# Element 1's q and k leave the opening of a two-layer transformer kernel for GpSimd, the first heads are stacked first, and TensorE is given idle products

**Profiler page.** How to read it: one execution, slowest core, us unless ns; L and a number is a source line. 1 busy time by engine, 2 the same in 40 slices (tenths; PEclk the granted TensorE clock), 3 DMA queues, 4 the chain that set the end, 5 groups by cost and what they waited for, 6 DMA issues and landing times.

```text
span 827.3 us, 17395 instructions
## 1 busy us (share of the span) xinstructions
PE 704.2 (85%) x6966; PEld 277.4 (34%) x6973; DVE 683.0 (83%) x1183; ACT 577.8 (70%) x1129; POOL 141.3 (17%) x279
## 2 busy tenths in 40 slices
PE   4858899989998887898669999999999999986376
PEld 4523334433333443444221222222222222324365
DVE  5598797788778656997699999999999999785764
ACT  1342777777777658788338999998998988885260
POOL 6223000000000215343340000000000000023130
PEclk9975999999999999999578999999999999999587
DMA  9690012101100000004540011010102000000001
GB/s 284 207 268 29 4 42 42 43 4 41 41 4 3 3 1 1 0 2 171 97 154 3 20 23 40 4 40 4 41 2 41 3 2 4 3 1 2 1 1 51
DMA packets 25548, 35.66 MB, mean 43 GB/s; under 512 B 5705, under 2 KB 12580, under 8 KB 25124
## 3 DMA queue, kind: packets, MB, share of 16 engines
q1 hardware_dynamic: 25468, 34.55, 15.4%
HBM read 20.52 MB, written 14.02 MB: 42 GB/s over the span
## 4 chain that ended last, share of the span: by engine, by line
PE 44%; DVE 36%; ACT 9%; issue 5%; POOL 3%; DMA 1%; SPq 0%; POOLq 0%; DVEq 0%; ACTq 0%
PE ps L1491 15%; DVE nmax L1112 13%; PE ps L1460 10%; DVE nmax_far L1112 10%; PE ps L1431 6%; ACT probs L837 4%; PE ps L1400 2%; DVE nmax_far L1115 2%; ACT OS L826 1%; DVE bn L999 1%; DMA X<-x_in 1%; POOL rstd L566 1%; PE ps L1473 1%; PE ps L1515 1%; PE ps L2170 1%
## 5 line engine op out<-in xcount | busy, mean ns | idle before, releaser
L837 ACT ACTIVATE probs<-ps 128x512 f32<-128x512 f32 (+1 forms) x832 | 438.1, 580 | 118.1 <-PE ps L1460 64.9
L1112 DVE TENSOR_REDUCE nmax<-ps 128x2 f32<-128x1024 f32 (+1 forms) x224 | 266.4, 1201 | 12.8 <-PE ps L1431 7.7
L1491 PE MATMUL ps<-probs,Vx 128*9 128x256 f32 x3328 | 250.5, 377 | 9.7 <-ACT OS L826 7.6
L1112 DVE TENSOR_REDUCE nmax_far<-ps 128x2 f32<-128x1024 f32 (+1 forms) x160 | 190.9, 1193 | 8.1 <-PE ps L1431 6.9
L1431 PE MATMUL ps<-TK,TQ 48*128 48x512 bf16 (+3 forms) x896 | 164.1, 378 | 33.2 <-DVE nmax L1112 15.6
L1460 PE MATMUL ps<-TQ,TK 51*128 51x512 bf16 (+3 forms) x896 | 161.7, 369 | 5.7 <-ACT probs L837 1.8
L1460 PEld LDWEIGHTS ps<-TQ,TK 51*128 51x128 bf16 x896 | 41.3, 93 | 167.2 <-ACT probs L837 151.4
L1491 PEld LDWEIGHTS ps<-probs,Vx 128*9 128x9 f32 x3328 | 51.8, 88 | 125.2 <-issue 66.4
L615 POOL TENSOR_TENSOR nmax<-nmax,zeros 128x16 bf16<-128x16 f32 x32 | 7.0, 220 | 466.4 <-DVE nmax L1120 405.3
L1431 PEld LDWEIGHTS ps<-TK,TQ 48*128 48x128 bf16 x896 | 43.0, 95 | 76.3 <-DVE nmax L1112 35.6
L1440 PE MATMUL ps<-half_bf 64*128 64x128 bf16 (+2 forms) x384 | 28.6, 227 | 0.0
(11 more groups left out here) (240 smaller groups left out, 791.5 us busy)
## 6 DMA issues: line engine op xcount, KB each, us to landing
stack<-arena SPq DMA_DIRECT2D x8, 768.0 KB, 4.1
TQ<-stack SPq DMA_DIRECT2D x32, 192.0 KB, 3.6
TK<-stack SPq DMA_DIRECT2D x32, 192.0 KB, 4.7
stack<-arena SPq DMA_DIRECT2D x8, 512.0 KB, 4.6
stack<-arena SPq DMA_DIRECT2D x8, 256.0 KB, 2.3
arena<-down_in SPq DMA_DIRECT2D x1, 1536.0 KB, 7.2
X<-x_in SPq DMA_DIRECT2D x2, 512.0 KB, 6.5
TMP<-rope_in SPq DMA_DIRECT2D x1, 1024.0 KB, 10.5
```

Of the source, the lines that this page charges most:

```text
L837: act.activation(probs[:, s % 2, j, 0:width], ps[:, second_bank(L, n, s, j), 0:width], ACT.Exp, scale=SCALE).then_inc(exps, 1)
L1112: dve.tensor_reduce(dst[:, :, pairs[0]], ps[:, at:at + 2, 0:keys], AX.X, ALU.max, negate=True)\
L1491: ins = pe.matmul(ps[32 * j:32 * j + VW, VALUE_BANK, q0:q1], Vx[:, n, kt, j, :], probs[:, s % 2, j, off:off + q1 - q0], start=(first and p ...
```

**Old kernel.**

| what | value |
| --- | --- |
| median of 3 runs | 830.98 us (830.77 to 831.71) |
| profiled execution, its own time | 829.08 us |
| its span | 827.3 us |
| busy share of the span: PE, DVE, ACT, POOL | 85%, 83%, 70%, 17% |
| the chain that ended last: PE, DVE, ACT, issue, POOL | 44%, 36%, 9%, 5%, 3% |
| ACT, L813, one bf16 part of 128x1024 | 1057 ns, 8 of them |
| TK from the stack, 192 KB | 4.7 us from issue to landing (median of 32) |

**Computes.**

```python
q_lat = (x @ Wq_down).reshape(b, t, H, L)          # the same for k and v
q = concat([q_lat @ Wq_up_c, rope(q_lat @ Wq_up_e)])
scores = einsum('bhqd,bhkd->bhqk', q, k) / sqrt(8)
att = softmax(where(causal, scores, -inf))         # then x V, @ Wc; norms and residual
...                                                # experts; second attention, without a mask
sel = top_64(x @ w_router)                         # per element; attention and ffn on 64 rows
out = x with the selected rows replaced by the block's result
```

**Change tried.**

- The opening: ACT copies the raw products of element 1's q and k (w 2 and 3) from PSUM to `full` and `rest`; POOL multiplies them by the rope tables and adds them. DVE no longer turns them, and takes over the subtraction of the first part for w 0 and 1 from POOL. The bf16 parts of w 2 and 3 are made on ACT after steps 1, 3, 8 and 9 of group 0; their subtractions move to POOL among the maxima of groups 0 and 1; their stack is written while group 1 runs.
- The stack of element 0 is written for heads 0 to 3 first and loaded (q on SP's queue, k on ACT's), then for heads 4 to 15.
- On PE, w 2's product goes ahead of element 0's values; w 3's product and element 1's values move among group 0's jobs (two halves of the product ahead of jobs 8 and 10, four quarters of the values ahead of jobs 14 to 17).
- `warm(o, count)` runs `count` products of the bf16 identity into a bank that is not in use, results never read: in the opening, twice ahead of each of group 0's jobs that has no other work put before it, and at eleven places of the tail.

```diff
...
 XN_AT, GATE_AT = 6, 8
-LAST_PARTS_AT = (4, 8)
+FIRST_PARTS_AT = {1: (2, 0), 3: (3, 0), 8: (2, 1), 9: (3, 1)}
...
+BESIDE_FIRST0 = {("k", 0): 8, ("k", 1): 10, ("v", 0): 14, ("v", 1): 15, ("v", 2): 16, ("v", 3): 17}
...
+        def load_side(queue, L, n, side):
+            rows = stack_d[L][side, G * n:G * (n + 1)].rearrange("(r e) d i t -> e (d i) r t", e=2)
+            for e in range(2):
+                queue.dma_start((TQ, TK)[side][64 * e:64 * e + STACK, n % BUFS, :, :], rows[e])\
+                    .then_inc(sem(f"loaded{L}{n % BUFS}"), 16)
...
-            def stack(L, w, k):
+            def stack(L, w, k, heads):
                 step = at[1] - at[0] if len(at) > 1 else 1
-                rows = stack_d[L][side, H * b:H * (b + 1)].rearrange("h d i t -> (h d) i t")
+                rows = stack_d[L][side, H * b + heads.start:H * b + heads.stop].rearrange("h d i t -> (h d) i t")
+                src = parts[4 * L + w][DH * heads.start:DH * heads.stop, k, :]
                 sp.dma_start(rows[:, at[0]:at[-1] + 1:step, :],
-                             parts[4 * L + w][:, k, :].unsqueeze(1).to_broadcast([P, len(at), T]))\
+                             src.unsqueeze(1).to_broadcast([DH * len(heads), len(at), T]))\
-            def restack(L, b, split=range(3)):
+            def restack(L, b, split=range(3), heads=range(H)):
                 for part in split:
-                    stack(L, q, part)
-                    stack(L, k, part)
-            def load(L, n):
-                for side, dst in ((0, TQ), (1, TK)):
-                    rows = stack_d[L][side, G * n:G * (n + 1)].rearrange("(r e) d i t -> e (d i) r t", e=2)
-                    for e in range(2):
-                        sp.dma_start(dst[64 * e:64 * e + STACK, n % BUFS, :, :], rows[e])\
-                            .then_inc(sem(f"loaded{L}{n % BUFS}"), 16)
+                    stack(L, q, part, heads)
+                    stack(L, k, part, heads)
+            def load(L, n, sides=range(2)):
+                for side in sides:
+                    load_side(sp, L, n, side)
...
                     sp.wait_ge(sem("pool_const"), POOL_CONSTS)
-                restack(L, 0)
+                restack(L, 0, heads=range(G))
                 sp.wait_ge(sem(f"stacked{L}0"), 96)
-                for n in range(BUFS):
+                load(L, 0, range(1 if L == 0 else 2))
+                restack(L, 0, heads=range(G, H))
+                sp.wait_ge(sem(f"stacked{L}0"), 192)
+                for n in range(1, BUFS):
-                restack(L, 1, range(2))
+                if L:
+                    restack(L, 1, range(2))
                 place_max(L, 0, 0)
-                restack(L, 1, range(2, 3))
-                if L == 0:
+                if L:
+                    restack(L, 1, range(2, 3))
+                else:
...
                         load(L, n + 2)
+                    if L == 0 and n == 1:
+                        restack(L, 1)
...
                             .then_inc(step, 1)
-                        if L == 0 and n == 0 and qh == 1:
+                        if L == 0 and (n, qh) == (0, 0):
+                            rope_add(2)
+                            rope_mults(3)
+                        if L == 0 and (n, qh) == (0, 1):
+                            rope_add(3)
+                        if L == 0 and (n, qh) == (1, 0):
+                            split(0, 2)
+                            split(0, 3)
+                        if L == 0 and (n, qh) == (1, 1):
+                            first_last_part(2)
+                            first_last_part(3)
...
             pool.wait_ge(sem("pool_const"), POOL_CONSTS)
-            for w in range(4):
-                split(0, w)
+            def rope_mults(w):
+                pool.wait_ge(sem("raw"), w - 1)
+                pool.tensor_tensor(full[:, w % 2, :], full[:, w % 2, :], rope[:, 0, :], ALU.mult)\
+                    .then_inc(sem("rotated_b"), 1)
+                pool.tensor_tensor(rest[:, w % 2, :], rest[:, w % 2, :], rope[:, 1, :], ALU.mult)\
+                    .then_inc(sem("rotated_b"), 1)
+            def rope_add(w):
+                pool.wait_ge(sem("rotated_b"), 2 * w - 2)
+                pool.tensor_tensor(full[:, w % 2, :], full[:, w % 2, :], rest[:, w % 2, :], ALU.add)\
+                    .then_inc(sem("qk_full0"), 1)
+            def first_last_part(w):
+                pool.wait_ge(sem("part1_0"), w + 1)
+                pool.tensor_tensor(parts[w][:, 2, :], rest[:, w % 2, :], parts[w][:, 1, :], ALU.subtract)\
+                    .then_inc(sem("split_done0"), 1)
...
+            rope_mults(2)
...
                                            ACT.Exp, scale=SCALE).then_inc(exps, 1)
+                        if L == 0 and n == 0 and s in FIRST_PARTS_AT:
+                            part(0, *FIRST_PARTS_AT[s])
...
             part(0, 0, 0)
+            to_xnT("ln0", LN0_BANK, range(2, CHUNKS))
+            part(0, 1, 0)
             part(0, 0, 1)
-            part(0, 1, 0)
-            to_xnT("ln0", LN0_BANK, range(2, CHUNKS))
             part(0, 1, 1)
+            def raw(w):
+                act.wait_ge(sem("qk_ps0"), w + 1)
+                act.wait_ge(sem("split_done0"), w - 1)
+                act.activation(full[:, w % 2, :], bank(QK_BANK[0][w], 2), ACT.Copy)
+                act.activation(rest[:, w % 2, :], bank(QK_BANK[0][w] + 2, 2), ACT.Copy).then_inc(sem("raw"), 1)
+            raw(2)
+            act.wait_ge(sem("stacked00"), 96)
+            load_side(act, 0, 0, 1)
             for ins in values(0, 0, V_BANK[0][0]):
-                ins.then_inc(sem("v_done0"), 1)
-            part(0, 2, 0)
-            part(0, 3, 0)
-            part(0, 2, 1)
-            part(0, 3, 1)
-            act.wait_ge(sem("v_ps0"), 2)
-            for ins in values(0, 1, V_BANK[0][1]):
...
             act.activation(FF["mask_bf"], FF["mask2"], ACT.Copy).then_inc(sem("moe_bf"), 1)
+            raw(3)
+            act.wait_ge(sem("v_ps0"), 2)
+            for ins in values(0, 1, V_BANK[0][1]):
+                ins.then_inc(sem("v_done0"), 1)
...
                 dve.wait_ge(sem("qk_ps0"), w + 1)
-                if w >= 2:
-                    dve.wait_ge(sem("split_done0"), w - 1)
...
             dve.tensor_copy(wv[0][:, :], bank(0)[:, 0:P]).then_inc(sem("folded"), 1)
+            for w in range(2):
+                dve.wait_ge(sem("part0_0"), w + 1)
+                dve.tensor_tensor(rest[:, w, :], full[:, w, :], parts[w][:, 0, :], ALU.subtract)\
+                    .then_inc(sem("rest_0"), 1)
             last_part(0, 1)
-            rotate(2)
-            rotate(3)
-            def beside_first0(jj):
-                for w, at in ((2, LAST_PARTS_AT[0]), (3, LAST_PARTS_AT[1])):
-                    if jj == at:
-                        last_part(0, w)
...
-            attend(0, PLANS[0], beside_first0, route_before, lambda: route_first(1, range(4, ROUTE_STEPS)))
+            attend(0, PLANS[0], lambda jj: None, route_before, lambda: route_first(1, range(4, ROUTE_STEPS)))
...
         def _(pe):
+            def warm(o, count):
+                blocks = o.shape[-1] // P
+                for _ in range(count):
+                    pe.matmul(o.rearrange("p (h k) -> p h k", h=blocks), ident_bf[:, :],
+                              ident_bf[:, :].unsqueeze(1).to_broadcast([P, blocks, P]), start=True, stop=True,
+                              skip_group_check=True)
...
                     at, keys, masked = plan.bank_of(what), plan.keys(jj), plan.on_diagonal(jj)
+                    if L == 0 and n == 0 and jj not in BESIDE_FIRST0.values():
+                        warm(bank(at), 2)
...
-                for name, value in (qk_full(L, 3), values_done(L, 1)):
+                for name, value in (qk_full(L, 3) if L else ("raw", 2), values_done(L, 1)):
...
+            pe.wait_ge(sem("act_const"), 1)
+            warm(bank(7), 8)
...
                                     ups2[:, :, 2 * side:2 * side + 2, :], start=True, stop=True)
-                ins.then_inc(sem("folded_ps"), 1)
+                    if h == H // 2 - 1:
+                        ins.then_inc(sem("folded_ps"), 1)
+                    if h % 2:
+                        warm(bank(7), 1)
+            warm(bank(7), 7)
...
-            pe.wait_ge(sem("folded"), 2)
-            values(0, 0, V_BANK[0][0]).then_inc(sem("v_ps0"), 1)
+            pe.wait_ge(sem("folded"), 2)
+            values(0, 0, V_BANK[0][0]).then_inc(sem("v_ps0"), 1)
+            pe.wait_ge(sem("act_const"), 2)
+            warm(bank(2), 8)
             pe.wait_ge(sem("v_done0"), 4)
-            q_or_k(0, 3, QK_BANK[0][3]).then_inc(sem("qk_ps0"), 1)
-            pe.wait_ge(sem("qk_full0"), 3)
-            values(0, 1, V_BANK[0][1]).then_inc(sem("v_ps0"), 1)
-            pe.wait_ge(sem("act_const"), 2)
-            pe.wait_ge(sem("qk_full0"), 4)
-            attend(0, PLANS[0], lambda jj: None)
+            def beside_first0(jj):
```

(37 more changed lines are left out.)

**After the run.** The edit saved 0.84% of the run time.

The changed kernel takes 821.22 us (median of 8 runs, 820.15 to 824.43) against 830.66 us for the kernel before (median of 8, 826.43 to 831.71). The ratio is 0.9916, 95% interval 0.9893 to 0.9940. The profiled execution took 820.77 us, span 819.0, against a span of 827.3 before: 8.3 us less.

The account below looks back on a forecast made before the run. The prediction took the kernel to be bound by DVE up to 74 us. Savings of 5 (earlier jobs) + 0.5 (second products) + 5 (tail) = 10.5 us gave 820.5 us, 8 times in 10 between 814 and 826.5.

Parts of the forecast that it names:

- 5.5 us of its 10.5 into the opening: Opening through group 0: jobs start 5 us earlier, and group 0's second products gain a net 0.5 us.
- 5 into the tail: Tail: idle products hold PE's clock, saving about 3 us in scatter back, 1.5 in gathering, 0.5 elsewhere.
- The start of group 0's jobs 5 us earlier: Opening: the load of heads 0 to 3, landed by about 44.5 us, starts the jobs 5 us earlier.
- Group 0's maxima as long as before: Group 0's maxima: 2.3 us of third parts lost, about that again added by w 3's product.
- Group 0's second products 0.5 us shorter: After group 0's maxima: a fast clock gains 1.5 us, four bf16 parts on ACT take back about 1.
- the scatter back: Tail: 32 products in 6.79 us; idle products save about 3 us if they hold the clock.
- The gathering: Tail: 16 products in 3.79 us; idle products save about 1.5 us if they hold the clock.
- the 0.5 us for the rest: Tail outside scatter back and gathering: idle products save 0.5 us if they hold the clock.
- The feared way to a slower kernel: Group 0's jobs: clock does not hold, idle pairs take about 0.9 us, PE paces some fifteen jobs; near 834 us.
- the forecast of 834 us for a lost clock: Whole kernel: time ends near 834 us if PE's clock does not hold among group 0's jobs.

**Why the prediction was right, and where its terms were not.**

The main cause of the gain is the tail: idle products on TensorE hold its clock where the kernel before let it fall to half, and the tail's dependent chain becomes 6.65 us shorter (74.95 to 68.30 us from the last output copy of the second attention to the end). With these products alone on the old kernel the time fell from 829.80 to 824.85 us (ratio 0.9934, 0.9912 to 0.9957); with everything but them it was 828.97 us (0.9990, 0.9967 to 1.0013). The whole change measured 821.22 against 830.66 us (0.9916, 0.9893 to 0.9940). What the opening adds can't be told from nothing: 0.8 us by the run with the new opening alone, 1.5 us by the ratio of the whole change against that of the tail's products alone, with intervals that overlap.

The prediction was 820.5 us, and the time came within 1 us of it, in part by luck. The sum put 5.5 us of its 10.5 into the opening and 5 into the tail. The two profiled executions differ by 8.3 us (the medians by 9.4), of which 1.65 lie ahead of that last output copy and 6.65 behind it: one term was far too large, the other too small.

- The start of group 0's jobs 5 us earlier: right. The first job moved from 49.71 to 43.30 us. The first maximum moved from 50.2 and 51.1 us (two executions of the old opening) to between 44.1 and 46.8 us (four of the new one). Not DVE but the load of heads 0 to 3 now starts the jobs, as forecast; it took about 6 us from its issue at 36.45 us rather than 4, and the idle pair ahead of the first job took another 0.69.
- Group 0's maxima as long as before, third parts out against w 3's product (element 1's k) in: wrong by 2.4 us. They took 25.37 us after 23.01. The product's share was sized rightly (DVE waited 1.36 and 1.01 us behind its halves; 2.3 was forecast). What the sum lacked is the price of the idle products themselves where the clock is still low: an early pair took 1.04 us instead of 0.60, and DVE waited 1.13 us behind it.
- Group 0's second products 0.5 us shorter (1.5 gained by the clock, 1 lost to bf16 parts on ACT): 1.9 us longer in the profiled execution, 33.45 us from the completed maxima to group 0's second output copy after 31.58. But this term differs between executions. Here one 12 KB store of maxima let its load go only after 3.09 us, PE waited 1.22 us behind it, a wait that the sum put at nothing, and the clock was 0.57 in the stretch that followed. Two of the bf16 parts (1.06 us each, at 97.47 and 99.80 us) cut the lead over the old kernel by another 0.9 us (exponentials at 96.49 us against 99.32, the output copy at 102.88 against 104.79). With w 3's product left out the store took 1.4 us, the clock was 1.00, and the second products took 31.33 us, close to the forecast.
- So of a lead of 6.4 us, 1.9 were left when group 0 ended and 1.65 at the last output copy; in the three other executions with the new opening the last copy came 0.1, 2.1 and 1.9 us ahead of the same trace of the kernel before. The step that failed is the carrying of the opening's 5.5 us to the end. Its surest loss is in the maxima, 2.4 us and more in all four.
- The tail: the scatter back (the 32 products that put the rows back) fell from 6.79 to 3.85 us (3 forecast). The gathering fell from 3.79 to 2.05 (1.5 forecast), of which 1.07 us reached the next common step of the chain. Too small was the 0.5 us for the rest: spreading the scores' row went from 1.98 to 1.10 us, and from the second normalisation to the block's output it took 9.07 us after 10.53, another 1.5 us.

The mechanism in the tail was right. Before, PE sat idle for 8.07 us ahead of the scores' row, and from 766 to 782 us the granted clock was 0.50, the lower of its two levels (1.2 of 2.4 GHz); with idle products in that stretch it is 1.00. The Trainium skill, "TensorE: Matmul & The Clock Gate", Part 1, says the same in general: the clock is let through at half or whole rate by how busy the array has been of late. The trace agrees, at 0.50 and 1.00.

The feared way to a slower kernel, that PE's clock would not hold among group 0's jobs, did not come: the clock there was 0.96. With the idle pairs taken out it did fall to 0.50 from 50 to 56 us, and the kernel took 822.45 us, not to be told from the whole change; the forecast of 834 us for a lost clock was for pairs still in place.

What stays open: whether a lead saved inside group 0 would reach the end, and what the idle pairs among its jobs are worth there. The run made for the first, with w 3's product left out, saved nothing in the maxima (25.80 us): its clock fell to 0.50 without that work, and DVE waited behind the idle pairs instead. A version with the bf16 parts elsewhere was not tried.

**What to carry to other kernels.**

In a tail of short dependent steps, look at the granted clock before the busy share. Here products that followed 8.07 us of idle ran at half clock (1.98 us in place of 1.10), and idle products into an unused bank, placed where TensorE waits anyway, took 6.65 us out of the tail. An earlier start of a pipeline is worth only what is left of it at a landmark behind the first steady group: take the lead at several landmarks and in several executions, and ask which wait the early engine meets next. Idle products that stand ahead of real work cost their own time: 0.69 us ahead of the first job, and 1.13 us of waiting on DVE behind a pair at the low clock.

**What the runs showed of the hardware that was not expected.**

- Taking work away went with a lower clock: with w 3's product left out, PE's clock was 0.50 between 58 and 62 us where the whole change has 1.00, the idle pairs took 1.03 us in place of 0.61, and the maxima became no shorter.
- DVE's addition of two SBUF operands took 2.15 us in the old kernel (from 32.05 us) where POOL's subtraction of the same size ran beside it until 33.11 us, and 1.23 us in the old kernel (at 44.01 us) and in the changed one (at 28.76 us) where POOL stood still. The Trainium skill, "GPSIMD Engine Reference", Key points, names this contention for DVE instructions with two SBUF inputs; the trace agrees.
- One 12 KB store of maxima to DRAM, issued at 72.35 us with the queues otherwise quiet, let its successor go only at 75.44 us; the median of the kernel's 32 is 1.4 us from issue to landing. In the kernel without the tail's idle products the same store was as slow (3.37 us to its successor), in the four other kernels it was not. Why is not known.
- The new opening reached its first maximum at 44.06, 46.28 and 46.78 us in three executions that have all its idle products, a spread larger than the 1.65 us that it gains at the last copy. Of the 2.2 us between the first two, 0.7 lie ahead of the second issue of the load of heads 0 to 3, 1.25 between it and PE's start (7.04 us in place of 5.79), and 0.25 in the idle pair. In the third the clock was 0.50 from 21 to 23 us in spite of the idle products ahead, and the first two projections took 8.80 us in place of 7.11.
